# A vision tower's tokenizer: shifted sums split into two halves of the maps, the residual spread over the first turns

## The edit

The planes in `z_dram` lose their border of zeros, and a shifted plane is added on the part of the output that it covers. The fold is written out without a hardware loop. The first 96 maps are loaded back in fold turn 13, summed by DVE in turns 18 to 20, transposed by PE in turns 20 to 22. The other 96 are summed on PE between the first `conv1` matmuls of octets 0 to 2. The residual of 112 patches is computed in each of turns 1 to 7 at the end of the turn, with 56 patches on each half of PE's columns, into the bank of the product, and `res` keeps two halves of partitions. The copy of `x_dram` and the first two image loads are issued earlier in the fold. Several buffers move to make room.

```diff
@@ buffers
-        res = sb("res", [HG, NHG, E])
+        res = sb("res", [128, NG, E])
-        z_dram = nc.dram_tensor("z_dram", [IMR, E, PP], F32, kind="Internal").ap()
+        z_dram = nc.dram_tensor("z_dram", [IMR, E, PIX], F32, kind="Internal").ap()
+        V_ACC = [PS[6], PS[5], PS[6]]
+        V_BANK = [[PS[7], PS[6], PS[7]], [PS[4], PS[5], PS[4]]]
@@ shifted planes
-        def shifted(c, t):
-            dy, dx = divmod(t, 3)
-            return z_in[:, c * TAPS + t, 2 - dy:2 - dy + P, 2 - dx:2 - dx + P]
+        def shifted(c, t, o):
+            (y, ys), (x, xs) = ((slice(max(0, 1 - d), P + min(0, 1 - d)), slice(max(0, d - 1), P + min(0, d - 1)))
+                                for d in divmod(t, 3))
+            return z_in[:, c * TAPS + t, y, x], o[:, ys, xs]
@@ SyncE
-            with sp.Fori(0, WBAT // 2 - 1) as i:
...
-            for h in range(2):
-                for c, before, n in ((1, v_sum, 1), (0, v_acc, 1), (2, v_sum, 2)):
-                    if h:
-                        sp.wait_ge(before, n)
-                    sp.dma_start(z_in[...], z_dram[...]).then_inc(v_in[c], 16)
...
+            for k in range(WBAT):
+                s = k % 2
+                if k == 2:
+                    sp.wait_ge(s_xst, 2 * 16)
+                    sp.dma_start(x_dram[2 * CIN:3 * CIN, :], x_dram[0:CIN, :]).then_inc(s_xcp, 16)
+                if k == 6:
+                    sp.wait_ge(s_xcp, 16)
+                    load_im(0, 0)
+                    load_im(1, 1)
+                if k + 2 < WBAT:
+                    sp.wait_ge(w_free, k + 1)
+                    load_maps(k + 2, s)
+                if k in (WBAT // 2, WBAT // 2 + 1):
+                    sp.wait_ge(w_zst[s], 64 * (WBAT // 4))
+                if k == WBAT // 2 + 1:
+                    load_z(0)
+                store_z(k, s)
+            for s in range(2):
+                sp.wait_ge(w_zst[s], 64 * (WBAT // 2))
+            sp.wait_ge(v_sum, CIN)
+            load_z(1)
@@ TensorE
-            for s in range(2):
-                fold_step(s, 0, s)
-            with pe.Fori(1, WBAT // 2) as i:
-                for s in range(2):
-                    fold_step(i * 2 + s, i, s)
...
+            def v_accumulate(c):
+                pe.wait_ge(v_in[c], 2 * 16)
+                need(pe, v_accc, c - 1)
+                o = V_ACC[c][0:EK, 0:PIX].rearrange("p (r q) -> p r q", q=P)
+                for t in ORDER:
+                    src, dst = shifted(c, t, o)
+                    mm = pe.matmul(dst, ident[0:EK, 0:EK], src, start=(t == ORDER[0]), stop=(t == ORDER[-1]),
+                                   skip_group_check=True)
+                mm.then_inc(v_acc, 1)
...
-            for g in range(NHG):
-                bank = PS[2 + g % 2]
...
-                for k in range(KQ):
-                    pe.matmul(bank[0:HG, 0:E], xnT[:, k, tk], v_sb[:, k, :], start=(k == 0), stop=False)
-                pe.matmul(bank[0:HG, 0:E], bbr[:, :], psum_w.rearrange("p k r n -> p (k r n)"), start=False, stop=False)
-                pe.matmul(bank[0:HG, 0:E], onehot[:, tk], emb_rows, start=False, stop=True).then_inc(s_res, 1)
-            pe.wait_ge(s_c1l, 3 * 16)
-            pe.wait_ge(s_resc, NHG)
+            def residual(g):
+                pe.wait_ge(v_trc, 2 * CIN)
+                pe.wait_ge(s_bb, 1)
+                need(pe, s_resc, 2 * g)
+                for k in range(KQ + 2):
+                    for h in range(2):
+                        tk = g * GT + h * HG
+                        w, m = ((xnT[:, k, tk:tk + HG], v_sb[:, k, :]) if k < KQ else
+                                (bbr[:, :], psum_w.rearrange("p k r n -> p (k r n)")) if k == KQ else
+                                (onehot[:, tk % SEQ:tk % SEQ + HG], emb_rows))
+                        mm = pe.matmul(accp[CH * h:CH * h + HG, 0:E], w, m, start=(k == 0), stop=(k == KQ + 1),
+                                       skip_group_check=True)
+                mm.then_inc(s_res, 1)
@@ product(G, s, pairs)
+                    if isinstance(G, int) and G == 0:
+                        pe.wait_ge(s_resc, NHG)
@@ pe_step(i, u)
                     product(i * 2 + ahead, ahead % 2, pairs[-1:])
-            for m in range(AHEAD):
-                for q in range(2):
-                    conv1(m, m % 2, q, m // 2 + 1)
+                elif 1 <= u <= NG:
+                    residual(u - 1)
+
+            for k in range(WBAT):
+                fold_step(k, k % 2)
+                if k >= WBAT - 1 - CIN and k < WBAT - 1:
+                    v_turn(0, k - (WBAT - 1 - CIN))
+            pe.wait_ge(s_c1l, 3 * 16)
+            pe.wait_ge(w_zcp, 2 * WBAT)
+            pe.wait_ge(v_trc, CIN)
+            conv1(0, 0, 0, 1)
+            conv1(0, 0, 1, 1)
+            conv1(1, 1, 0, 1)
+            v_accumulate(0)
+            conv1(1, 1, 1, 1)
+            pe.wait_ge(w_evl, 2 * WBAT)
+            v_accumulate(1)
+            v_turn(1, 0)
+            conv1(2, 0, 0, 2)
+            conv1(2, 0, 1, 2)
+            v_accumulate(2)
+            v_turn(1, 1)
+            v_turn(1, 2)
             slots(pe, pe_step)
@@ ScalarE, after the fold
-            for u in range(-2, 0):
-                act_step(0, u)
+            act_step(0, -2)
+            v_copy(0)
+            act_step(0, -1)
+            v_copy(1)
+            v_out(1, 0)
+            v_copy(2)
+            v_out(1, 1)
+            v_out(1, 2)
@@ VectorE
+            for k in range(WBAT):
+                low_weights(k, k % 2)
+                if k + 2 < WBAT:
+                    low_maps(k + 2, k % 2)
+                if k >= WBAT - 3 - CIN and k < WBAT - 3:
+                    v_add(k - (WBAT - 3 - CIN))
...
-            for g in range(NHG):
+            def keep_residual(g):
                 dve.wait_ge(s_res, g + 1)
-                dve.tensor_copy(res[:, g, :], PS[2 + g % 2][0:HG, 0:E]).then_inc(s_resc, 1)
+                for h in range(2):
+                    dve.tensor_copy(res[CH * h:CH * h + HG, g, :], accp[CH * h:CH * h + HG, 0:E])\
+                        .then_inc(s_resc, 1)
@@ dve_step(i, u), after coefs
+                if 2 <= u < 2 + NG:
+                    keep_residual(u - 2)
```

More of the change, by code:

```diff
@@ L97, in tokenizer @@
         x_lp = x_l.rearrange("p (c r q) -> p c r q", r=PAD, q=PAD)
-        o = 0
+        z_in = mid[0:EK, 0:IMR * PIX].rearrange("p (t r q) -> p t r q", r=P, q=P)
+        pixel_stats = mid[0:GT, 0:12 * CW]
+        o = HG * HALF
+        assert IMR * PIX <= o
         xnT = mid[:, o:o + KQ * TOK].rearrange("p (k t) -> p k t", t=TOK); o += KQ * TOK
[L101 to L104, removed]
+        v_sb = mid[:, o:o + KQ * E].rearrange("p (k e) -> p k e", e=E); o += KQ * E
+        psum_w = mid[:, o:o + E].rearrange("p (k r n) -> p k r n", r=2, n=QN); o += E
+        psum_a = mid[:, o:o + WBAT * QN].rearrange("p (k n) -> p k n", n=QN); o += WBAT * QN
+        bbr = mid[:, o:o + HG]; o += HG
+        onehot = mid[0:2 * HP + 1, o:o + 2 * SEQ]; o += 2 * SEQ
+        emb_rows = mid[0:2 * HP + 1, o:o + E]; o += E
         r2_h, r2_l = (mid[:, o + m * TAPS * CH // 2:o + (m + 1) * TAPS * CH // 2].bitcast(F16)
@@ L107, in tokenizer @@
         o += TAPS * CH
-        pixel_stats = mid[0:GT, o:o + 12 * CW]; o += 12 * CW
         assert o <= 2 * HG * HALF
@@ L120, in tokenizer @@
         g2r_f = g2r[:, :, :].rearrange("p n q -> p (n q)")
-        v_t = g1_0[0:EK, 0:CIN * PIX].rearrange("p (a q) -> p a q", q=PIX)
+        v_t = res[0:EK, :, :].rearrange("p g e -> p (g e)")[:, 0:CIN * PIX].rearrange("p (a q) -> p a q", q=PIX)
+        z_buf = [g2s_f[:, s * 4 * PIX:(s + 1) * 4 * PIX].rearrange("p (b n q) -> p b n q", b=2, q=PIX) for s in range(2)]
         w_f = g1_0[:, 0:TAPS * CH].rearrange("p (t c) -> p t c", c=CH)
@@ L125, in tokenizer @@
         w_f2 = g1_1[:, 0:TAPS * CH].rearrange("p (t c) -> p t c", c=CH)
[L126 to L131, removed]
         r1_h, r1_l = sb("r1_h", [128, TAPS, CH], F16), sb("r1_l", [128, TAPS, CH], F16)
@@ L160, in tokenizer @@
         s_xs = sem("s_xs"); s_xst = sem("s_xst"); s_xcp = sem("s_xcp"); s_tr = sem("s_tr"); s_trc = sem("s_trc")
-        s_go = sem("s_go"); s_sh = sem("s_sh"); s_imz = sem("s_imz"); s_zero = sem("s_zero")
+        s_sh = sem("s_sh"); s_zero = sem("s_zero")
         w_in = [sem("w_in0"), sem("w_in1")]; w_hi = sem("w_hi"); w_lo = sem("w_lo"); w_free = sem("w_free")
@@ L183, in tokenizer @@
             (vecs[:], a["vecs"]), (ident[:], a["ident"]),
-            (c1_f[:], a["c1"]), (onehot, a["onehot"]), (emb_rows, a["emb_rows"]),
+            (c1_f[:], a["c1"]), (onehot, a["onehot"][:, 0:2 * SEQ]), (emb_rows, a["emb_rows"]),
             (cz_f[0:CH], a["cz"]), (cz_f[CH:128], a["cz"]),
@@ L208, in slots @@
                 step(0, u)
-        V_ORDER = [(0, 1), (0, 0), (0, 2), (1, 1), (1, 0), (1, 2)]
-        def shifted(c, t):
-            dy, dx = divmod(t, 3)
-            return z_in[:, c * TAPS + t, 2 - dy:2 - dy + P, 2 - dx:2 - dx + P]
+        def shifted(c, t, o):
```

(160 more changed lines are left out.)

6 lines of the change are left out of this document (removed).

## The computation

```python
x = (x - mean) / (1e-06 + std) / 4            # per patch and channel
x = conv1(x)                                  # 3 -> 64 channels, 3x3
residual = x
x = gelu(group_norm(x)); x = rconv1(x)        # 64 -> 64, 3x3
x = gelu(group_norm(x)); x = rconv2(x)        # 64 -> 64, 3x3
x = residual + x
x = conv(x, proj_w, stride=16)                # 64x16x16 -> 192
embeddings = x + row_emb[row_pos] + col_emb[col_pos]
```

## Where the time went without the edit

| | before |
|---|---|
| time, median of 3 runs | 1652.16 us (1650.06 to 1653.02) |
| the profiled execution, its own time | 1651.82 us |
| its span | 1650.0 us |
| busy over the span: PE, DVE, ACT, POOL | 1426.3, 938.4, 892.6, 661.6 us |
| 197 to 282 us (85 us): PE, DVE, ACT, POOL busy | 55.30, 20.25, 4.05, 0.00 us |
| 282 to 297 us (15 us): PE, DVE, ACT, POOL busy | 3.65, 7.32, 3.13, 3.37 us |
| PE clock granted from 197 to 282, from 297 to 359, from 421 to 483 us | 0.80, 0.84, 1.00 |
| matmuls of `conv2` (L429) over all 98 turns, two groups | 419.2 and 201.5 us |
| 168 of the residual's PE instructions (L394), 193 to 292 us | 32.0 us busy, mean 343 ns |
| 32 shifted additions on DVE (L722), 193 to 292 us | 13.5 us, mean 421 ns |
| last fold turns begin on PE at | 170.42, 176.66, 182.91, 189.15 us |
| last fold evictions end, ACT and DVE | 196.9, 197.8 us |

### One profiled run, no edit

The page is one execution under the profiler, slowest core; times in us unless marked ns, Lnnn a source line. Parts: engine busy times, 40 slices in busy tenths (PEclk is TensorE's granted clock), DMA queues, the critical chain, the costliest instruction groups (busy, mean ns, idle before and its releaser), DMA issues. The chain is left out here.

```text
span 1650.0 us, 52800 instructions
## 1 busy us (share of the span) xinstructions
PE 1426.3 (86%) x21033; PEld 890.1 (54%) x21033; DVE 938.4 (57%) x2990; ACT 892.6 (54%) x1488; POOL 661.6 (40%) x311
## 2 busy tenths in 40 slices
PE   2999758778999999999999999999967567699996
PEld 1788535334554555555555555555554436566664
DVE  6555431566665666566566566566612647567665
ACT  4454300477777777677677677677622123254442
POOL 3000000466767676677667676677631000000000
PEclk9999969789999999999999999999988577699998
DMA  4644560233444344344344444344315010021100
GB/s 103 191 132 125 161 130 10 72 96 100 109 110 105 98 112 106 98 104 110 97 108 104 99 109 106 98 104 112 76 27 143 2 29 3 1 59 31 55 0 15
DMA packets 138559, 142.26 MB, mean 86 GB/s; under 512 B 13351, under 2 KB 120879, under 8 KB 138320
## 3 DMA queue, kind: packets, MB, share of 16 engines
q1 hardware_dynamic: 137648, 136.24, 32.3%
q10 hardware_dynamic: 704, 3.05, 0.6%
HBM read 76.89 MB, written 11.89 MB: 54 GB/s over the span
## 5 line engine op out<-in xcount | busy, mean ns | idle before, releaser
L429 PE MATMUL bank<-imgs,r_h 64*64 64x450 f16 (+2 forms) x7056 | 419.2, 381 | 31.1 <-issue 17.8
L566 ACT ACTIVATE g<-bank,gn 128x256 f32<-128x256 f32 x392 | 189.4, 564 | 293.7 <-DVE gn L783 293.7
L833 POOL TENSOR_TENSOR vv<-vv,expo 128x8 f32<-128x8 f32 x101 | 165.4, 1637 | 454.0 <-DVE vv L770 454.0
L429 PEld LDWEIGHTS bank<-imgs,r_h 64*64 64x64 f16 x7056 | 197.2, 109 | 208.4 <-issue 89.5
L845 POOL TENSOR_TENSOR mid<-g2s,mid 128x1024 f16<-128x1024 f32 x98 | 264.1, 2694 | 7.2 <-ACT mid L591 5.7
L446 PE MATMUL bank<-big,mid 128*56 128x384 f16 x1792 | 234.6, 329 | 15.6 <-POOL mid L845 10.6
L839 POOL TENSOR_TENSOR imgs<-g,imgs 128x1024 f16<-128x1024 f32 x98 | 209.1, 2134 | 83.8 <-DVE gn L783 83.8
L450 PE MATMUL bank<-big,mid 128*56 128x192 f16 x1792 | 222.3, 247 | 0.0
L429 PE MATMUL bank<-imgs,r_l 64*64 64x480 f16 (+2 forms) x3528 | 201.5, 369 | 0.0
L591 ACT ACTIVATE mid<-g2s 128x1024 f16<-128x1024 f32 x98 | 198.3, 2023 | 2.7 <-DMA g2s<-g2r 2.7
L576 ACT ACTIVATE g2r<-bank,gn 128x256 f32<-128x256 f32 x392 | 190.5, 584 | 14.8 <-DMA g2s<-g2r 14.5
(11 more groups left out here) (189 smaller groups left out, 1763.7 us busy)
## 6 DMA issues: line engine op xcount, KB each, us to landing
g2s<-g2r SPq DMA_DIRECT2D x392, 128.0 KB, 2.5
im<-x_dram SPq DMA_DIRECT2D x294, 134.7 KB
g<-in_proj SPq DMA_DIRECT2D x48, 256.0 KB, 3.7
w<-in_w SPq DMA_DIRECT2D x16, 576.0 KB, 5.2
z_dram<-mid SPq DMA_DIRECT2D x96, 68.3 KB
mid<-z_dram SPq DMA_DIRECT2D x6, 1093.5 KB, 11.0
x_dram<-big ACTq DMA_DIRECT2D x2, 1488.4 KB, 10.0
big<-in_x SPq DMA_DIRECT2D x3, 784.0 KB, 8.7
```

The costliest lines, as they stand in the source:

```text
L429: mm = pe.matmul(o[:, :, lo:hi, xl:xh], w[CH * r:CH * r + CH, t, :], img(s, part)[CH * r:CH * r + CH, 2 * h:2 * h + 2, lo + dy - 1:hi + dy ...
L566: op = act.activation(g1[s][:, k, :], c1p[s][k // 2][:, (k % 2) * PIX:(k % 2) * PIX + PIX], ACT.Gelu, bias=gn[s][:, 1, 0, k:k + 1], scale= ...
L833: pool.tensor_tensor(vv[:, 2], vv[:, 1], expo[:, 0:2 * QN].rearrange("p (l n) -> p l n", l=2), ALU.pow)\
```

## Timing with the edit

The edit saved 4.7% of the run time.

| | before | after |
|---|---|---|
| time, median | 1652.59 us (4 runs) | 1574.72 us (4 runs, 1570.77 to 1577.12) |
| ratio to before, 95% interval | | 0.953 [0.9515, 0.9545] |
| profiled execution, its own time and its span | 1651.82, 1650.0 us | 1577.12, 1575.3 us |
| busy PE, DVE, ACT, POOL | 1426.3, 938.4, 892.6, 661.6 us | 1400.4, 926.5, 890.9, 661.2 us |

A forecast was written before the change was run, and what follows sets the result against it. Everything later was taken to wait for the first conv2, so shortening the stretch before it shortens the run. The sum was -74 + 3 (turns) + 3 (fold) = -68 us, giving 1584 us, range 1573 to 1604.

The forecast's parts named there:

- The first `conv2` starts at about 225 instead of 298.5 us, 74 us less: Between fold and first conv2: half the planes summed inside the fold, the residual moved out, the octets' chain beside the sums; -74 us.
- 3 us given back in the fold: In the fold: DVE's added sums and the load of planes queuing ahead of map loads cost 3 us.
- The second load: After the fold: it can start near 195.5 us and, unpadded, deliver three channels at about 204, 208 and 212.
- the third sum: Before the first conv2: TensorE sums three channels at 6.1 us each, the third done at about 223 us.
- the load of planes ahead of the small map loads: In the fold: the planes' load queues ahead of map loads, part of the 3 us given back.
- VectorE's sums: In the fold: they add about 4 us to three turns of 6.24 us with little slack, part of the 3 us.
- The two float32 column halves overlap, so a turn gets 3 us.: Residual in seven turns: if float32 halves overlap as the product's do, each turn gets 3 us of residual.
- A turn becomes 9.4 instead of 9.0 us, 3 us in all.: Seven residual turns: conv2 and conv1 need about 6.5 us, and idle time and slow conv2 absorb most residual; 3 us lost.
- The strongest way to be slower is that the written-out fold starves for instructions.: Fold: three more us in each of 24 turns, with 3 us more per residual turn, 1676 us; slower overall 0.02.
- halves that do not overlap: Residual turns: without overlap each turn grows by 3 us more, giving 1604 us.

## Looking back

### Why the prediction was nearly right, and which terms were mis-sized

**What made the kernel faster.** Before, the loads and sums of the folded maps, the residual, and the first octets' chain stood one after another between the last fold matmul and the first `conv2`: 102.7 us. After, the stretch is 28.6 us, and that difference of 74.1 us is the gain of 74.7 us in the profiled spans. The rest (-2.8, +5.8, -3.7, -1.6, +1.7 us along the kernel) nearly cancels. The largest part is the residual: it kept TensorE for 42.5 us in that stretch, and in turns 1 to 7 it costs nothing that can be measured. Put back as one block ahead of the turns, still on two column halves, it made the changed kernel 26.5 us slower (seven calls, one every 3.89 us: 27.2 us, 15.3 less than the old block).

The traces split the 74.1 us further. With the first 96 maps loaded and summed only behind the fold, and all else as in the changed kernel, the stretch was 45.1 us, 57.6 less than the 102.7 of the kernel before. The residual's 42.5 us and the 14.5 us of the chain from the first `conv1` to the first `conv2` are 57.0 of them. So the unpadded planes, their freer loads and the sums that moved from VectorE to TensorE brought 0.6 us in net. The other 16.5 us (45.1 to 28.6) are the early half, and it cost at most 4.5 us in the fold. This is one order of taking away. Taken back one at a time, the early half was worth 13.3 us (11 by the ratios) and the hidden chain 9.9 us (6 by the ratios), the chain less than its length, since beside the sums it delays them. The unpadded planes and the loads were not tried by themselves.

**"The first `conv2` starts at about 225 instead of 298.5 us, 74 us less", and 3 us given back in the fold.** The net was right: 227.4 us, 71.1 us sooner, where 71 had been forecast. The second load was issued at 199.64 instead of about 195.5 us, and the third sum ended at 226.6 instead of about 223: both about 4 us later, 3 of which are the fold's.

The 3 us for the fold came out by luck in part. The fold took 5.8 us longer and started 2.8 us earlier, and the sum had no term for that start. Of its two causes one was right, the load of planes ahead of the small map loads: one fold turn took 8.21 instead of 6.24 us. The other failed: VectorE's sums, put at about 4 us in three turns with little slack, delayed no turn. Three turns grew by 0.4 us each, and 0.32 us of each is TensorE's transposes. The other 2.5 us lie in the first four turns of the fold, where the sum had nothing; in one of them ScalarE waited 3.82 us for a map load issued right behind the copy of `x_dram`, but no run shows that this is the cause. The cause of the earlier start is open too: writing the fold out did not bring it (44.42 us in the old kernel with the fold written out, 44.46 before), and two clears of the padded planes, 1.14 us each on VectorE, are gone ahead of it.

**"The two float32 column halves overlap, so a turn gets 3 us."** Right: 2.91 us a call. With only the order of its loops exchanged, the same matmuls took 5.77 us, the turn 12.12 instead of 9.26 us, and the kernel 24 us more in the median, 20 of them in these seven turns. The Trainium skill, "TensorEngine Tiling (Array Packing)", under "Theoretical Speedup", gives up to 2x for a small dimension of at most 64, here the 56 columns of weights; 5.77 / 2.91 = 1.98 agrees, for float32.

**"A turn becomes 9.4 instead of 9.0 us, 3 us in all."** This is the term that was mis-sized. The time from the first `conv2` to the first `product` was forecast 3 us longer and came out 3.7 us shorter, and these 6.7 us are what the profiled spans gained beyond the forecast (74.7 against 68 us). The 9.4 us were right: 6.5 us of `conv2` and `conv1` and 2.9 of residual, and from turn 1 to turn 8 the seven turns took 65.8 us, 9.40 each. The 9.0 us were not. They were read from two turns, of 7.9 and 10.0 us, and the seven took 65.3 us, 9.33 each. So the residual cost 0.5 us instead of 3.

The turn without a residual is not set by TensorE's work but by the loop through statistics, normalization and gelu. Between turns 1 and 9 of the kernel before, `conv2` waited six times for ScalarE's gelu, 12.7 us together, and behind four of these waits 36 matmuls took up to 3.89 instead of 2.06 us; the granted clock over 66 us of this stretch was 0.90. With the residual in the gap TensorE was busy for 65.07 of 66 us at a granted clock of 1.00. Two runs show that the work was free there. With three quarters of the residual left out, 13.7 us less work, the kernel took 1577.15 us and gained nothing that can be measured: the waits were back at up to 1.63 us and the clock at 0.93. With the residual in one block ahead of the turns, the seven turns took 65.4 us, against 65.8 with the residual in them. How much of the loss is the wait and how much the clock no run took apart.

The rest of the 6.7 us had no term. Turn 0 took 6.5 instead of 8.8 us: the float32 sums now stand right ahead of it, and its `conv2` matmuls ran at a granted clock of 1.00 from the start. With the octets' chain put behind the sums, so that TensorE waited ahead of turn 0, it took 8.6 us again. Turn 8 took 7.3 instead of 8.9 us; why is open. With 4 us gained instead of 3 lost, the sum would have been 1577 us; the measured median is 1574.7.

**"The strongest way to be slower is that the written-out fold starves for instructions."** It did not: with nothing but the written-out fold the old kernel took 1653.93 us, a ratio of 1.0003 [0.999, 1.0016]. The three us a turn that I had put on it came from no row.

**The range of 1573 to 1604 us** held the median by 1.7 us. Its upper end was kept for halves that do not overlap; that kernel would take about 1599 us, as the run with the exchanged loops did. The lower end left too little for turns that get shorter.

### What to carry to other kernels

Look for a block that keeps one engine busy while the pipeline behind it hasn't started, and for a stretch of that pipeline in which the same engine waits: the block can be nearly free there. Price it by the loop that sets the turn, not by the engine's sum; a gap that TensorE waits in may also cost its clock, so filling it can give time back. Read the length of a turn over all the turns that the change touches, as two neighbours can mislead. Two independent small matmuls should alternate between the column halves one by one; the same work, first eight on one half and then eight on the other, took twice as long. A bulk load issued in the middle of a tuned stream delays the small loads behind it, and that price belongs in the sum.

### What the runs showed of the hardware

Alternating between column halves doubled the rate of float32 matmuls with 128 rows and 56 columns of weights (2.91 against 5.77 us for 32 instructions). The float16 matmuls of the product overlap too (1792 x 328 ns = 588 us in 233.7 us busy); what they would take in another order no run shows.

The sums of nine planes, 18 instructions, took 3.81 us at a granted clock of 1.00 (2.4 GHz) and 6.99 us at 0.53, nearly all of it at the lower level (1.2 GHz), in the same kernel; how many of the three got which differed from trace to trace. In the trace with the exchanged loops two of the three had 3.81 us, and the first `conv2` came at 222.03 instead of 227.40 us. Of these 5.4 us, 3.6 are the shorter sums (14.0 against 17.6 us) and 1.5 the planes, which came sooner (204.27 against 205.80 us). The runs of the changed kernel lie 6 us apart (1570.77 to 1577.12); whether this is the reason is not shown, as only one of them has a trace. The spread is as large as some of the effects looked for here.

A bulk load of three times 864 KB on the queue stretched the issue of the four small stores behind it from 1.4 to 4.46 us, and the map load behind them landed 10.6 us after its issue.

The granted clock between the fold and the first `conv2` was 0.77 before (196 to 298 us) and 0.70 after (199 to 227 us): this stretch still has 8 of 28 us without a matmul.
